# Skip term summed on TensorE, gate on VectorE, and the residual added in the output projection's bank

### Which function is being tuned?

```python
def mamba_block(x, ip_w, cw, cb, xp_w, dtp_w, dtp_b, A_log, Dp, op_w):
    xi, z = jnp.split(jnp.einsum('bsd,ed->bse', x, ip_w), 2, axis=-1)
    xi = silu(causal_conv4(xi, cw) + cb)                      # 256 channels
    dt, Bm, Cm = jnp.split(jnp.einsum('bse,fe->bsf', xi, xp_w), [DR_, DR_ + DS_], axis=-1)
    dt = softplus(dt @ dtp_w.T + dtp_b)
    dA = jnp.exp(dt[..., None] * -jnp.exp(A_log))             # 16 states
    dBu = dt[..., None] * Bm[:, :, None, :] * xi[..., None]
    # h = dA * h + dBu, ys = sum over the states of h * C
    y = ys + xi * Dp                                          # skip
    y = y * jax.nn.silu(z)                                    # gate
    return jnp.einsum('bse,de->bsd', y, op_w)                 # output projection
for l in range(4):
    h = h + mamba_block(rmsnorm(h, norm_w[l]), ...)           # residual
h = rmsnorm(h, final_norm_w)[:, 64:, :]
# then x = attention, cross-attention and GEGLU, each with layer norm and residual
```

### What does the change do?

The skip becomes a matmul: a diagonal matrix dg of D_param, written by GpSimd once a layer, times u, as the first term of psY's sum. The gate moves from GpSimd to VectorE, which reads psY directly. The residual H enters the output projection's bank, now psP[1], as a matmul with the identity ahead of the projection's two. ScalarE squares from that bank and then copies it to H. The matmuls between the projection's halves that nobody reads (`keep_busy`) write psP[0] instead. The buffers w1, w2, pre and al are no longer separate ones: the first three lie in the last buffer of the ring of states, the fourth in A.

```diff
         Wxp = sb("Wxp", [P, L, NH, XPW])
         Wdt = sb("Wdt", [P, L, DI])
         Wop = sb("Wop", [P, L, NH, P])
-        al = sb("al", [P, L * NH * NS])
         ch = sb("ch", [P, L, NCH])
         A = sb("A", [P, L * NH * NS])
-
-        pre = sb("pre", [P, B * SC])
+        dg = sb("dg", [P, 2, NH, P])
...
         yg = sb("yg", [P, NH, T])
+        w1, w2, pre = hs[0:CD, HRING - 1, 0, 0:P], hs[:, HRING - 1, 1, 0:P], hs[:, HRING - 1, 2, 0:B * SC]
...
-            def gate(U, h):
-                t0 = first_needed(U)
-
-                pool.wait_ge(y_done, U * NH + h + 1)
-                nc.gpsimd.tensor_tensor(yg[:, h, t0:], yg[:, h, t0:], sz[:, U % 2, h, t0:],
-                                        ALU.mult).then_inc(g_ready, 1)
-
...
+            def skip_weights(l):
+
+                if l >= 2:
+                    pool.wait_ge(reduce_done, (l - 1) * B * NP)
+                nc.gpsimd.tensor_tensor(dg[:, l % 2], eye[:].unsqueeze(1).broadcast_to([P, NH, P]),
+                                        ch[:, l, CH_D:CH_D + NH].unsqueeze(2).broadcast_to([P, NH, P]),
+                                        ALU.mult).then_inc(dg_set, 1)
+
...
             pool.wait_ge(folded, 1)
             for h in range(NH):
                 times_u(0, h)
+            pool.wait_ge(small_in, 16 * 3)
+            pool.wait_ge(eye_in, 16)
+            skip_weights(0)
+            skip_weights(1)
             for U in range(STEPS):
                 f = U + 1
                 drive(U, 2)
                 if U > 0:
                     times_u(U, 1)
-                    gate(U - 1, 1)
                 times_c(U, 0)
                 drive(U, 4)
                 for i in range(1, 7):
                     times_c(U, i)
                 if U % B == 0 and U // B + 1 < L:
                     fold(U // B + 1)
+                    if U > 0:
+                        skip_weights(U // B + 1)
                 times_c(U, 7)
                 drive(U, 10)
                 if f < STEPS:
                     times_u(f, 0)
                 times_c(U, 8)
                 times_c(U, 9)
-                gate(U, 0)
                 times_c(U, 10)
                 times_c(U, 11)
-            gate(STEPS - 1, 1)
...
                     act.wait_ge(x_in, 16)
                     act.wait_ge(pre_act, 2)
+                    nc.scalar.activation(sq[:], seq(f), ACT.Square).then_inc(sq_ready, 1)
                 else:
 
-                    act.wait_ge(h_updated, f - B + 1)
-                nc.scalar.activation(sq[:], seq(f), ACT.Square).then_inc(sq_ready, 1)
+                    act.wait_ge(out_done, f - B + 1)
+                    nc.scalar.activation(sq[:], psP[1][:, 0:T], ACT.Square).then_inc(sq_ready, 1)
+
+            def residual(U):
+                t0 = first_needed(U)
+                act.wait_ge(out_done, U + 1)
+                nc.scalar.activation(seq(U)[:, t0:], psP[1][:, t0:T], ACT.Copy).then_inc(h_updated, 1)
 
...
                     decay(U, i)
                 if f < STEPS:
                     square(f)
+                    if U > 0:
+                        residual(U - 1)
                     rstd(f)
                 decay(U, 4)
                 drive_input(U, 1)
                 if f < STEPS:
                     front_out(f)
                 else:
+                    residual(U - 1)
                     fin_square(0)
                     fin_deviation(0)
...
+            residual(STEPS - 1)
...
                 dve.wait_ge(rstd_ready, f + 1)
+                if f >= B:
+                    dve.wait_ge(h_updated, f - B + 1)
                 l = f // B
                 nc.vector.scalar_tensor_tensor(xn[:, DC - 1:], seq(f), ch[:, l, CH_NORM:CH_NORM + 1], psP[U_RMS][:, 0:T],
                                                ALU.mult, ALU.mult).then_inc(xn_ready, 1)
 
-            def skip(U, h):
-                t0, l = first_needed(U), U // B
+            def gate(U, h):
+                t0 = first_needed(U)
 
                 dve.wait_ge(reduce_done, U * NP + (h + 1) * NG)
-                nc.vector.scalar_tensor_tensor(yg[:, h, t0:], u[:, U % 2, h, t0:], ch[:, l, CH_D + h:CH_D + h + 1],
-                                               psY[:, t0:T], ALU.mult, ALU.add).then_inc(y_done, 1)
-
-            def residual(U):
-                t0 = first_needed(U)
-                dve.wait_ge(out_done, U + 1)
-                nc.vector.tensor_tensor(seq(U)[:, t0:], seq(U)[:, t0:], psP[0][:, t0:T],
-                                        ALU.add).then_inc(h_updated, 1)
+                nc.vector.tensor_tensor(yg[:, h, t0:], sz[:, U % 2, h, t0:], psY[:, t0:T], ALU.mult).then_inc(g_ready, 1)
...
                 for i in range(NP):
                     if U > 0 and i == 2:
-                        skip(U - 1, 1)
-                    if U > 0 and i == 3:
-                        residual(U - 1)
+                        gate(U - 1, 1)
                     if i == 4 and f < STEPS:
                         normalise(f)
                     if i == 10:
-                        skip(U, 0)
+                        gate(U, 0)
...
-            skip(STEPS - 1, 1)
-            residual(STEPS - 1)
+            gate(STEPS - 1, 1)
...
                 for _ in range(n):
-                    nc.tensor.matmul(psP[1][:], ones[:], ip[:, 0, :], start=True, stop=True)
+                    nc.tensor.matmul(psP[0][:], ones[:], ip[:, 0, :], start=True, stop=True)
...
             def reduce(U, i):
                 h, n0, n = PIECES[i]
                 t0 = first_needed(U)
-                if n0 == 0 and (U > 0 or h > 0):
-
-                    pe.wait_ge(y_done, U * NH + h)
+                if n0 == 0:
+                    if U > 0 or h > 0:
+
+                        pe.wait_ge(g_ready, U * NH + h)
+                    pe.wait_ge(dg_set, U // B + 1)
+                    nc.tensor.matmul(psY[:, t0:T], dg[:, U // B % 2, h, :], u[:, U % 2, h, t0:], start=True, stop=False)
                 pe.wait_ge(z_done, U * NP + i + 1)
                 for m in range(n):
                     last = nc.tensor.matmul(psY[:, t0:T], eye[:], hs[:, (U * NP + i) % HRING, m, t0:],
-                                            start=(n0 + m == 0), stop=(n0 + m == NS - 1))
+                                            start=False, stop=(n0 + m == NS - 1))
                 last.then_inc(reduce_done, 1)
 
             def out_proj(U, h):
...
                     pe.wait_ge(proj_evac, min(U + 2, STEPS) * NU)
                     if U == STEPS - 1:
 
-                        pe.wait_ge(h_updated, U)
+                        pe.wait_ge(fin_ln, 2)
+                    nc.tensor.matmul(psP[1][:, t0:T], eye[:], seq(U)[:, t0:], start=True, stop=False)
 
                 pe.wait_ge(g_ready, U * NH + h + 1)
-                last = nc.tensor.matmul(psP[0][:, t0:T], Wop[:, U // B, h, :], yg[:, h, t0:],
-                                        start=(h == 0), stop=(h == NH - 1))
+                last = nc.tensor.matmul(psP[1][:, t0:T], Wop[:, U // B, h, :], yg[:, h, t0:],
+                                        start=False, stop=(h == NH - 1))
                 if h == NH - 1:
                     last.then_inc(out_done, 1)
```

More of the change, by code:

```diff
@@ L66, in mamba_phase @@
         eps, nil = sb("eps", [P, 1]), sb("nil", [P, max(SIZES), 1])
-        w1 = sb("w1", [CD, P])
-        w2 = sb("w2", [P, P])
         ip = sb("ip", [P, L, 2 * DI])
@@ L114, in mamba_phase @@
         dA_ready, pdA_ready, scan_done = sem("dA_ready"), sem("pdA_ready"), sem("scan_done")
-        z_done, reduce_done, y_done, g_ready = sem("z_done"), sem("reduce_done"), sem("y_done"), sem("g_ready")
+        dg_set, z_done, reduce_done, g_ready = sem("dg_set"), sem("z_done"), sem("reduce_done"), sem("g_ready")
         out_done = sem("out_done")
@@ L144, in _ @@
         def _(sp):
-            for dst, src in ((w1[:], dram["pre_w1"]), (ctxT[:], dram["ctxT"]), (w2[:], dram["pre_w2"])):
+            for dst, src in ((w1, dram["pre_w1"]), (ctxT[:], dram["ctxT"]), (w2, dram["pre_w2"])):
                 sp.dma_start(dst, src).then_inc(pre_in, 16)
             sp.dma_start(H[:, :, SC:T], dram["xT"]).then_inc(x_in, 16)
-            for dst, src in ((ones[:], dram["ones"]), (ch[:], dram["ch"]), (al[:], dram["al"])):
+            for dst, src in ((ones[:], dram["ones"]), (ch[:], dram["ch"]), (A[:], dram["al"])):
                 sp.dma_start(dst, src).then_inc(small_in, 16)
@@ L278, in _ @@
             act.wait_ge(pre_mm, 1)
-            nc.scalar.activation(pre[:], psP[0][:, 0:B * SC], ACT.Silu).then_inc(pre_act, 1)
+            nc.scalar.activation(pre, psP[0][:, 0:B * SC], ACT.Silu).then_inc(pre_act, 1)
             act.wait_ge(pre_mm, 2)
@@ L286, in _ @@
             act.wait_ge(small_in, 16 * 3)
-            nc.scalar.activation(A[:], al[:], ACT.Exp).then_inc(a_exp, 1)
+            nc.scalar.activation(A[:], A[:], ACT.Exp).then_inc(a_exp, 1)
             act.wait_ge(a_exp, 1)
@@ L315, in front_out @@
                 if f >= 2:
```

(7 more changed lines are left out.)

### What did one profiled run look like?

One profiled execution on the slowest core, in us unless ns is written; L12 is line 12 of the kernel. 1 busy time (PEld: TensorE's weight loads), 2 busy tenths in 40 slices (PEclk: granted clock), 3 DMA queues, 4 the chain that ended last, 5 costly groups with the idle time before them and its releaser, 6 DMA issues. The chain is left out here.

```text
span 485.1 us, 5221 instructions; the slowest of 8 cores (474.1 to 485.1 us)
## 1 busy us (share of the span) xinstructions
PE 402.4 (83%) x1608; PEld 260.1 (54%) x1608; DVE 358.9 (74%) x388; ACT 267.1 (55%) x616; POOL 307.7 (63%) x204
## 2 busy tenths in 40 slices
PE   7607888898978989979889676389999899998886
PEld 3305455456545556546556554265665566656565
DVE  1058998998988998998998999906566535768634
ACT  4576586595784685776676771112634423545324
POOL 0137999999999899999997986720334322433110
PEclk9957999998997998999899799599999959999989
DMA  6089494593596570580640840014000000000000
GB/s 132 3 215 298 114 263 140 112 296 110 131 278 202 126 311 1 162 273 5 213 178 3 235 157 0 1 41 176 1 0 1 1 0 1 1 1 1 1 1 22
DMA packets 22195, 51.05 MB, mean 105 GB/s; under 512 B 3060, under 2 KB 10968, under 8 KB 22168
## 3 DMA queue, kind: packets, MB, share of 16 engines
q1 hardware_dynamic: 22168, 50.72, 35.6%
HBM read 50.13 MB, written 0.59 MB: 105 GB/s over the span
## 5 line engine op out<-in xcount | busy, mean ns | idle before, releaser
L241 POOL TENSOR_TENSOR hs<-hs,Cb 128x960 f32<-128x960 f32 (+1 forms) x96 | 180.9, 1907 | 16.9 <-DVE hs L465 16.5
L601 PE MATMUL psY<-hs,eye 128*128 128x320 f32 (+1 forms) x512 | 153.7, 454 | 27.3 <-DVE yg L428 23.2
L601 PEld LDWEIGHTS psY<-hs,eye 128*128 128x128 f32 x512 | 102.3, 205 | 74.8 <-DVE yg L428 27.0
L465 DVE TENSOR_TENSOR_SCAN hs<-dA,psB 128x960 f32<-128x960 f32 (+1 forms) x72 | 131.6, 1846 | 0.0
L445 DVE TENSOR_TENSOR psB<-Bb,psV 128x960 f32<-128x960 f32 (+1 forms) x72 | 72.9, 1012 | 25.6 <-DMA Bb<-bc_rows 19.5
L363 ACT ACTIVATE dA<-dt,A 128x319 f32<-128x319 f32 x184 | 85.4, 545 | 0.0
L795 POOL TENSOR_TENSOR pr<-pr,rinv 128x512 f32<-128x512 f32 x32 | 33.5, 1047 | 74.0 <-DVE rinv L1270 74.0
L222 POOL TENSOR_TENSOR dB<-Bb,dtu 128x960 f32<-128x960 f32 x24 | 53.2, 2215 | 10.2 <-DMA Bb<-bc_rows 10.2
L465 DVE TENSOR_TENSOR_SCAN hs<-psB,dB 128x960 f32<-128x960 f32 x24 | 51.6, 2151 | 3.5 <-ACT psB L363 2.9
L1131 ACT ACTIVATE pr<-at_S,nmax 128x256 f32<-128x256 f32 x64 | 29.6, 472 | 27.3 <-DVE nmax L1264 27.3
L565 PE MATMUL psP<-xn,cw 128*128 128x320 f32 x128 | 38.1, 452 | 1.7 <-DVE xn L421 1.1
(11 more groups left out here) (162 smaller groups left out, 518.3 us busy)
## 6 DMA issues: line engine op xcount, KB each, us to landing
Bb<-bc_rows SPq DMA_DIRECT2D x40, 480.0 KB, 10.0
Cb<-bc_rows SPq DMA_DIRECT2D x30, 480.0 KB, 13.1
Cb<-bc_rows SPq DMA_DIRECT2D x10, 384.0 KB, 11.4
cw<-in_cw SPq DMA_DIRECT2D x4, 512.0 KB, 14.4
Bb<-bc_rows SPq DMA_DIRECT2D x8, 160.0 KB, 13.4
ip<-in_ip SPq DMA_DIRECT2D x4, 256.0 KB, 13.1
wq<-in_wq SPq DMA_DIRECT2D x2, 512.0 KB, 10.7
wo<-in_wo SPq DMA_DIRECT2D x2, 512.0 KB, 11.4
```

Of the source, the lines that this page charges most:

```text
L241: nc.gpsimd.tensor_tensor(hs[:, r, 0:n, t0:], hs[:, r, 0:n, t0:], Cb[:, U % 2, n0:n0 + n, t0:], ALU.mult).then_inc(z_done, 1)
L465: nc.vector.tensor_tensor_scan(hs[:, (U * NP + i) % HRING, 0:n].rearrange("p n t -> p (n t)"), decays, drive, 0.0, ALU.mult, ALU.add).then ...
L601: last = nc.tensor.matmul(psY[:, t0:T], eye[:], hs[:, (U * NP + i) % HRING, m, t0:], start=(n0 + m == 0), stop=(n0 + m == NS - 1))
```

### How long did it take before?

| | |
|---|---|
| median of 3 runs | 485.57 us |
| profiled execution, its own time | 486.9 us |
| its span, slowest core | 485.1 us |
| spans of the eight cores | 474.1 to 485.1 us |
| mean granted TensorE clock of the cores | 0.926 to 0.950 of full |
| TensorE busy | 402.4 us (83%) |
| VectorE busy | 358.9 us (74%) |
| GpSimd busy | 307.7 us (63%) |
| ScalarE busy | 267.1 us (55%) |

### What happened to the run time?

The edit saved 1.6% of the run time.

The changed kernel takes 478.07 us, median of 4 runs (476.35 to 479.51), against 485.45 us for the kernel before beside it (485.09 to 486.26): a ratio of 0.9843, 95% interval 0.9818 to 0.9868. The profiled execution took 476.35 us with a span of 474.6 us on its slowest core. Spans of the eight cores go from 468.0 to 474.6 us at a mean granted clock of 0.942 to 0.956; before, 474.1 to 485.1 us at 0.926 to 0.950.

What follows compares the result with a forecast made beforehand. GpSimd was taken to bound the mamba stage, VectorE after the change. Five steps gave 4.5 us, the narrower last layer and its start about 1, the end 0.4: together 6 us, so 479.5 us, range 476 to 483.5.

Steps and rivals of the forecast that it cites:

- its largest term, 4.5 us: Mamba stage: five GpSimd-bound steps at 0.9 us each, together 4.5 us of gain.
- GpSimd sets a step of about 35 us: Mamba stage's steady stretch: GpSimd, busy 34.86 of 35 us, sets the step, with VectorE close behind.
- VectorE becomes the limit, the add goes: 0.6 us a step: VectorE: skips become gates and the residual add goes, saving 0.6 us a step; VectorE limits about 1 us below today.
- the late square and the stall behind it: VectorE's waits for the norm, 1.9 us in three steps, should mostly go because ScalarE squares straight from the bank.
- ScalarE's copy is off the path: ScalarE gets 0.43 us of copy, off the path.
- 0.35 us at the end: End of the chain: one diagonal matmul of about 0.35 us is added in the backlog of 32 matmuls.
- 1.4 us forecast for three matmuls a step: TensorE gets three matmuls, 1.4 us a step, against 2.15 us a step waiting for the square; off the path.
- The estimate for the skip weights on GpSimd: GpSimd: skip weights of 256 columns once a layer, estimated at 0.69 us, or 0.35 a step.
- its strongest risk: More TensorE work prolongs the lower clock, the ring of states waits on the reduction: 487 us; chance of slower 0.05.

Runs made afterwards that it cites:

- residual half alone: Kernel before plus only H's matmul into psP[1], the square from the bank and the copy back; skip and gate as they were: 481.84 us, ratio 0.9898.
- skip and gate half alone: Changed kernel with the residual undone: VectorE adds the residual from psP[0], ScalarE squares from H: 483.34 us, ratio 0.9953.

### Why was the prediction right about the time and wrong about the cause?

**The time.** The prediction said 479.5 us with a range of 476 to 483.5 and a chance of 0.88 for faster. The kernel takes 478.07 us against 485.45, a gain of 7.4 us where 6 were forecast. The sum came close by luck: its largest term, 4.5 us, had a cause that the runs do not bear out, and some 1.7 us of the gain came from TensorE's clock in attention, which it did not count on.

**The main cause.** The gain of the mamba stage comes from the way from the output projection to the next norm. Before, the sum went to VectorE, whose program had the residual add behind a scan of 2.15 us; in one step the projection ended at 144.00 us, the add started at 145.92 and ScalarE's square at 146.41. Now H is summed in the bank and ScalarE squares from it as soon as it is free. Means over the six steps and eight cores say how much that is worth: the square began 1.34 us behind the projection before and 0.31 after, but ScalarE has nine decays of its own ahead of the square, and it stood idle in front of it for 0.79 us before and 0.12 after. These 0.67 us, and 0.05 of a shorter square, account for the 0.73 us by which each of six stretches of the stage became shorter. Behind the square follow, one after the other, the sum over channels, Ln, Exp and then ScalarE's decays of piece 4, for which VectorE's scan of that piece waits about 0.6 us in every step. From ScalarE's decays of piece 2, which wait for VectorE's scan of piece 1, to that scan of piece 4 the mean over steps and cores was 10.46 us before and 9.61 after. The six stretches of the stage that hold this way took 146.1 us before, 141.8 after and 141.6 with the residual half alone; with the skip and gate half alone they took 146.4. With the changed kernel's square put behind its copy, about half a microsecond more on the way, they took 145.0, 0.53 more each: the way is paid for one to one.

**"GpSimd sets a step of about 35 us" was the step that failed.** It was read from GpSimd being busy 34.86 of 35 us. With the gates off GpSimd, the skip on TensorE and the residual left on VectorE the stage from the first yg instruction of VectorE to the last took 258.2 us against 259.0 before, and the kernel 483.34 us. With GpSimd's load left as it was and the residual half alone the stage took 255.3 us. With about 10 us of idle multiplications put back on GpSimd in the changed kernel it lost 1.9 us, of which 1.7 in the three steps in which GpSimd also folds weights. Full as it looked, GpSimd waited for VectorE's scans even before: 7.1 us between 60 and 270 us on one core, 11.1 in the changed kernel, 5.3 with the idle multiplications. The forecast of 4.5 us for five GpSimd-bound steps had the size of the stage's gain of 5.4 and another origin. The Trainium skill, in "Perfetto Trace Analysis", section "Identifying the Most-Contended Engine", says of the engine with the highest occupancy: "Optimize this engine first." Here that pointed at GpSimd, and the measurement decides against it: taking the gates off it, with the skip matmuls that this brings, was worth 0.75 us of stage, and putting its time back cost 1.9. The Trainium skill also advises, in "Perfetto Trace Analysis", section "Optimization Strategy", to find the gaps on the engine one optimises for and what ends them. Done for VectorE, this agrees with the trace: its waits of 0.43 and 0.6 us for ScalarE in a step were the mark of the binding way.

**"VectorE becomes the limit, the add goes: 0.6 us a step".** Half right. The durations were (the gate takes 0.467 us, the skip took 0.530), and VectorE's busy time in the stage fell from 237.1 to 233.2 us. But with 0.46 us a step of idle VectorE work put back where the residual had been, 3.2 us in all, the stage grew by only 1.3 us: VectorE takes most of it out of its waits, in the mean from 0.19 us to nothing at the norm and from 0.56 to 0.48 at the scan behind it. That kernel as a whole took 481.46 us, 3.4 more than the changed one; what lies outside the stage is taken up below. The prediction named the late square and the stall behind it, and took them as a side gain of VectorE; they were the main thing.

**"ScalarE's copy is off the path".** Right as placed: the copy (0.41 us) runs while TensorE sums the squares. Placed ahead of the square it costs 3.8 us of stage, and 3.3 us of gain over the kernel before are left instead of 7.4.

**TensorE.** It was forecast off the path but for 0.35 us at the end. Without the two skip matmuls the last stretch before the last gate fell from 10.09 to 9.50 us, so 0.6, and the stage by 1.2 us in all; the kernel took 477.53 us, inside the scatter. The price for the end was too low by a quarter of a microsecond, most likely because a matmul of this kernel shows as two in the rows and one of them was counted: the 32 of the last sum are 16 states, 9.73 us, or 0.61 us a matmul. In the same way the 1.4 us forecast for three matmuls a step were too little, since three of 320 columns take 1.78 us in the rows (x6). The estimate for the skip weights on GpSimd was near, 0.62 us for 0.69.

**What is left of the 7.4 us.** The mean span of the eight cores fell by 7.4 us too, from 479.1 to 471.7: 5.3 in the stage, 2.5 behind it, and 0.3 lost ahead of it (58.7 and 59.0 us to the first yg instruction). Behind VectorE's last yg instruction the cores took 159.0 to 164.0 us before and 158.2 to 159.8 after. About 0.8 of that is the GpSimd gate in front of the last projection half (0.72 us and its hand-over), which is gone; the lower levels, 159.0 and 158.2, differ by this. The kernel with the residual half alone, which keeps the GpSimd gate, has 159.1 as its lowest, the five others 158.2 to 159.7. The rest, some 1.7 us in the mean of the cores, is TensorE's clock in attention, whose instructions are the same. Four cores of the profiled execution before took 163.9 to 164.0 us there, none after. On these four TensorE was busy 148.7 us for the same matmuls that took 143.8 to 143.9 on the other four, at a mean granted clock of 0.96 against 0.99: that difference is all of theirs. Of two cores before, 0 and 2, the stretch 380 to 400 us at granted clocks 0.74 and 0.91 (1 is 2.4 GHz, and the other level 1.2 GHz, so a part of the stretch ran at the lower one):

```profile
core 0: us, PE busy (x) PEld busy (x) DVE busy (x) ACT busy (x) POOL busy (x), PEclk, DMA share, GB/s
...
380.00:400.00 20.00, 18.40 (x88) 13.02 (x86) 7.97 (x16) 6.81 (x25) 5.21 (x5) 0.74 0.00 0
...
core 2: us, PE busy (x) PEld busy (x) DVE busy (x) ACT busy (x) POOL busy (x), PEclk, DMA share, GB/s
...
380.00:400.00 20.00, 18.41 (x105) 13.27 (x102) 8.09 (x18) 7.92 (x29) 5.49 (x6) 0.91 0.00 1
```

Core 0 took 163.9 us behind its last skip and core 2 159.2. On both TensorE had been busy for 30.00 of the 30 us up to 380; then came a stretch of 5 us with 3.40 busy (from 385 on core 0, from 380 on core 2), and in the 5 us behind it the granted clock was 0.50 on core 0 and 0.68 on core 2. Since the slowest of eight cores counts, one core with the long attention is enough to make a run longer. The six other kernels had between none and six such cores in their profiled execution: none with idle multiplications on GpSimd, two with the copy before the square, three with the skip and gate half alone and three without the skip matmuls, five with idle work on VectorE, and six with the residual half alone. It is not mere scatter of one execution: the mean span of the eight cores was 471.3 to 473.1 us in the four runs of the changed kernel and 475.5 to 476.6 in all four with idle work on VectorE, 3.7 more in the mean, of which the stage explains 1.3. What in a kernel moves this clock is open: no run isolates it, and so how much of the change's own gain it would keep is not known. It did not go the way the prediction named as its strongest risk, a lower clock from more matmuls; the cores' mean clock went up, from 0.926 to 0.950 before to 0.942 to 0.956 after.

### What carries over to other kernels?

An engine at 99% busy in a steady stretch need not be the limit: relieve it alone, or load it with idle work, before you count its time as gain. Look for small waits of the same size in every step, and follow the way that ends them back through the engines' program order; a short instruction that stands behind a long one in another engine's program is a candidate. Here an add of 0.46 us behind a scan of 2.15 us kept ScalarE waiting 0.79 us a step, and it hid more than half of what moving skip and gate brings: 0.75 us of stage while the add was there, 1.7 us on top of its removal. And a wait that is taken away is worth only the time for which the next engine stood idle: the square had started 1.34 us behind the projection, but ScalarE's decays filled a part of that, and 0.73 us a step was gained.

### What did the runs show of the hardware that was not expected?

Filler multiplications of 320 columns on GpSimd took 0.71 us with both inputs the same rows, the gates 0.86 with two different ones; the output tiles differ too, and no run takes the two apart. ScalarE squared 320 columns in 0.41 us from the bank in PSUM and in 0.47 us from H in SBUF; the Trainium skill, in "ScalarE: Activation LUTs", section "Step-by-step: what each stage is for", says that ScalarE is closer to PSUM but speaks of destinations, and these rows show the same for the source. From VectorE's last gate to the end, nearly all attention with the same instructions, the kernels with the gate on VectorE took 158.2 to 163.5 us on their cores, mostly near 158.3, 159.8 or 163.1. On two cores of the changed kernel whose clock was read there the mean granted clock was 0.99 at 158.3 us and 0.98 at 159.8 (cores 0 and 5).
